# A Perceiver block on one core: rounding the next context block on POOL in four instructions of 448 elements or in one of 1792

## The chip, the core and the metric

The kernel runs on one core of a Trainium2 chip. A core has TensorE (PE, matmuls; its weight loads are shown as PEld), VectorE (DVE), ScalarE (ACT), GpSimd (POOL) and SyncE (SP, which here only issues DMAs). The metric is the device time of one launch in microseconds (us). Each engine takes its own instructions in order; between engines, and between an engine's own dependent instructions, a kernel waits on semaphores.

## The reference

128 latent rows of 256 numbers pass through four layers. Each has a cross attention, a second mixing step and a feed-forward step, each added to x. In layers 0, 2 and 3 the cross attention has the 128 rows as queries and a context of 12544 rows as keys and values, in 16 heads of 16:

```python
x = x + _L0_xattn_ref(_layernorm(x), ctx_1024, mask, q_w, q_b, k_w, k_b, v_w, v_b)
...
q, k, v = split_heads(query @ Wq + bq), split_heads(key @ Wk + bk), split_heads(value @ Wv + bv)
logits = einsum('bhqd,bhkd->bhqk', q, k) / sqrt(DH) + mask
out = einsum('bhqk,bhkd->bhqd', softmax(logits), v)
```

Layer 1 has an attention of another form, whose kernel part (`cross_attention`) the change does not touch. All is float32.

## The kernel before, in words

`cross_attention_turned` (from L667) does the cross attention of layers 0, 2 and 3. Its names in the profile begin with L0x, L2x and L3x. The context is taken in NB = 14 blocks of KB2 = 896 keys; `HALF` is 448 and `DC` = 2 is the number of 128-row chunks of the 256 channels. So a context block in on-chip memory, `ctx`, is 128 partitions x 2 x 896 = 1792 elements each.

To keep float32 accuracy with a faster matmul type (float32r, fp32r in the profile), each matrix is split into a rounded part, HIGH, and the remainder, LOW, and the product is made of HIGH x HIGH, HIGH x LOW and LOW x HIGH. For the context block POOL does this in `split_ctx`: L877 copies `ctx` into `ctx_part[HIGH]`, which rounds it (a CAST in the profile), L878 waits until that is written, and L879 subtracts it from `ctx` to make `ctx_part[LOW]`.

What POOL does in a block b, in its order (L910 to L916): `split_ctx(b + 2)`, which first waits for the load of that context block (`ctx_loaded`), and then for the projections that last read the buffer; `keep_top` (L884) and `take_step` (L890), which wait for the last maxima of block b; `scale_acc` (L898), which waits for ScalarE.

VectorE works in groups: a block has 4 groups of 4 heads, a group 4 waves. For each wave it takes two maxima of scores from PSUM (L1261). After a group, `raise_top` (L1285) joins the maxima of a group, and `split_top` writes them, rounded and remainder, into the query matrix `nat`: L1295 is a copy of 128x4 elements, which rounds, L1297 a subtraction of 128x4 elements with both inputs in on-chip memory. Then come the other maxima, and in the right waves L1221 (the remainder of k), L1272 and L1274 (the last value tile) and L1304 (the accumulator).

TensorE interleaves four things in its written order: maxima of scores (L994), scores (L1007), every fourth wave the transposition of `nat` (`turn_q`, L1016, which waits until L1297 is done: `raised`) with the products of probabilities and values (L1027), and the projection of the next context block (L969 and L975), which waits for the split of that block (`ctx_split`, L958). ScalarE makes exponentials (L1158) and copies.

SP issues the DMAs in one order: for each block the load of the context two blocks on (L778), which waits for the split of the block before (`ctx_split`, L774), then the 24 transfers that lay k out in `k_stack` (L804), which wait for `k_split`.

In the prologue of a layer VectorE normalizes x (L1232, 128x256), while POOL clears buffers (L846, L849, L852; between L849 and L852 it waits for nothing).

Of the kernel before, what the change touches and what calls it, by code (L numbers as in the profile page):

```python
# [15 lines left out]
DC = D // P  # L16
# [7 lines left out]
class Module:  # L24
# [5 lines left out]
    def sb(self, name, shape, dtype=F32):  # L30
        return self.stack.enter_context(self.nc.sbuf_tensor(f"{self.name}_{name}", shape, dtype))
# [4 lines left out]
    def sem(self, name):  # L36

        if name not in self.sems:
            self.sems[name] = self.nc.alloc_semaphore(f"{self.name}_{name}")
        return self.sems[name]  # L40
# [612 lines left out]
HALF = KB2 // 2  # L653
# [9 lines left out]
HIGH, LOW = 0, 1  # L663
# [3 lines left out]
def cross_attention_turned(nc, st, name, w, mask_kind):  # L667

    m = Module(nc, name)
    sb, ps, sem = m.sb, m.ps, m.sem  # L670
# [12 lines left out]
    ctx, ctx_part = sb("ctx", [P, DC, KB2]), sb("ctx_part", [P, 2, 2, DC, KB2], F32R)  # L683
# [51 lines left out]
    def m_done(n):  # L735
        return (n + 1 - (n >= M_O) if n < NB * M_BLOCK else NB * M_BLOCK - (n < NB * M_BLOCK + M_O))
# [25 lines left out]
    with nc.Block() as block:  # L762

        @block.gpsimd
        def _(e):
            clear_last(e, st["last"])
# [74 lines left out]
        @block.gpsimd  # L841
        def _(e):
            e.memset(ones[:], 1.0).then_inc(sem("ones_made"), 1)
            e.wait_ge(sem("ones_made"), 1)
            e.tensor_scalar(minus[:], ones[:], -1.0, None, ALU.mult).then_inc(sem("minus_made"), 1)
            e.memset(nat[:], 0.0).then_inc(sem("nat_set"), 1)  # L846
            e.wait_ge(sem("nat_set"), 1)
            if mask_kind:
                e.memset(nat[:].rearrange("p s (r d) -> p s r d", r=2)[:, :, :, MASK:MASK + 2], 1.0).then_inc(sem("nat_set"), 1)  # L849
            else:  # L850
                e.nop().then_inc(sem("nat_set"), 1)
            e.memset(v[:, :, :, :, HD:VW], 0.0).then_inc(sem("v_set"), 1)  # L852
            e.wait_ge(sem("v_set"), 1)
            e.memset(v[:, :, :, :, HD:HD + 1], 1.0).then_inc(sem("v_set"), 1)
            e.memset(tops[:, 0, :, 2:3], -3e38).then_inc(sem("tops_set"), 1)
            e.memset(acc[:], 0.0).then_inc(sem("acc_zero"), 1)

            def make_mask():
                e.wait_ge(sem("mask_loaded"), 16)
                if mask_kind == "int":  # L860
                    e.tensor_scalar(mask[:], raw[:], 0.0, -BIG, ALU.is_gt, ALU.mult).then_inc(sem("mask_split"), 1)
                else:
                    e.tensor_scalar(mask[:], raw[:], -1e9, None, ALU.mult).then_inc(sem("mask_split"), 1)
                e.wait_ge(sem("mask_split"), 1)
                e.tensor_copy(mask_part[:, HIGH], mask[:]).then_inc(sem("mask_split"), 1)
                e.wait_ge(sem("mask_split"), 2)
                e.tensor_tensor(mask_part[:, LOW], mask[:], mask_part[:, HIGH].bitcast(F32), ALU.subtract).then_inc(sem("mask_split"), 1)

            def split_ctx(b):
                odd = b % 2  # L870
                e.wait_ge(sem("ctx_loaded"), b * 16)
                if b == 2:
                    e.wait_ge(sem("projected"), ITEMS)
                if b > 2:
                    e.wait_ge(sem("pair_x_made"), pair_count(b - 2, PAIRS - 1))
                    e.wait_ge(sem("pair_y_made"), pair_count(b - 2, PAIRS - 1))
                e.tensor_copy(ctx_part[:, odd, HIGH], ctx[:]).then_inc(sem("ctx_high"), 1)  # L877
                e.wait_ge(sem("ctx_high"), b)  # L878
                e.tensor_tensor(ctx_part[:, odd, LOW], ctx[:], ctx_part[:, odd, HIGH].bitcast(F32),  # L879
                                ALU.subtract).then_inc(sem("ctx_split"), 1)  # L880

            def keep_top(b):
                e.wait_ge(sem("raised"), 12 * b + 12)
                e.tensor_copy(tops[:, (b + 1) % 2, :, 2], top[:, b % 2]).then_inc(sem("kept"), 1)  # L884

            def take_step(b):
                e.wait_ge(sem("raised"), 12 * b + 12)
                if b:
                    e.wait_ge(sem("alpha"), b)
                e.tensor_tensor(step[:], tops[:, b % 2, :, 2], top[:, b % 2], ALU.subtract).then_inc(sem("stepped"), 1)  # L890

            def scale_acc(b):
                e.wait_ge(sem("alpha"), b + 1)
                if b:
                    e.wait_ge(sem("m_free"), m_done(m_o_at(b - 1)))
                e.wait_ge(sem("acc_zero"), 1)
                a = acc[:, :, 0:HD + 1]
                e.tensor_tensor(a, a, alpha[:].unsqueeze(2).broadcast_to([P, HX, HD + 1]), ALU.mult).then_inc(sem("scaled"), 1)  # L898

            if mask_kind:  # L900
                make_mask()
            e.wait_ge(sem("v_weights"), 16)
            e.tensor_copy(wv_part[:, HIGH], wv).then_inc(sem("v_weights_high"), 1)
            e.wait_ge(sem("v_weights_high"), 1)
            e.tensor_tensor(wv_part[:, LOW], wv, wv_part[:, HIGH].bitcast(F32), ALU.subtract).then_inc(sem("v_weights_split"), 1)
            e.wait_ge(sem("nat_filled"), 1)
            heads = nat[:].rearrange("q s (r e) -> q (s r) e", r=2)
            e.tensor_copy(heads[:, :, HD:2 * HD].bitcast(F32R), heads[:, :, 0:HD]).then_inc(sem("nat_filled"), 1)
            split_ctx(1)
            for b in range(NB):  # L910
                if b + 2 < NB:
                    split_ctx(b + 2)
                if b + 1 < NB:
                    keep_top(b)
                take_step(b)
                scale_acc(b)  # L916
# [2099 lines left out]
```

## Time and profile before

| | |
|---|---|
| time, median of 3 runs | 2301.52 us (2295.64 to 2306.38) |
| time of the profiled execution | 2303.03 us |
| its span, first to last instruction | 2301.2 us |
| mean granted TensorE clock | 0.996 of full speed |
| TensorE matmuls busy | 2214.2 us, 96% of the span |
| VectorE busy | 1624.9 us, 71% |
| ScalarE busy | 1479.2 us, 64% |
| POOL busy | 412.9 us, 18% |

The profiled execution is one execution, 1.5 us above the median of the runs. Its span goes from the first instruction to the last; its own time is 1.8 us more. Layer 0's cross attention lies at about 4 to 470 us, layer 2's at 1246 to 1706, layer 3's at 1745 to 2205. A busy share is an average over all stages; what a wait is worth is read at the place where it stands.

### The profile page before, as it was taken

The numbers are of one execution on the slowest core, as the hardware profiler recorded it, in microseconds if no ns is written. First come the engines' busy times: TensorE is split into PE (matmuls) and PEld (weight loads), VectorE is DVE, ScalarE is ACT, GpSimd is POOL, SyncE is SP. The second block draws the span as 40 slices with busy tenths as digits, with TensorE's granted clock in tenths as the row PEclk, the third lists the DMA queues.
The fourth block names the chain that finished last, engine by engine and source line by source line (L and its number), as shares of the span: only waits on it lengthen the run. The fifth ranks groups of instructions, "written<-read, shape, count | busy, mean of one in ns | idle before, by whom it ended". The sixth has DMA issues, their size and how long they took to land. (4 is left out here: it accounts for less than half of the span.)

```text
span 2301.2 us, 75514 instructions
## 1 busy us (share of the span) xinstructions
PE 2214.2 (96%) x30421; PEld 1923.9 (84%) x30421; DVE 1624.9 (71%) x3699; ACT 1479.2 (64%) x3183; POOL 412.9 (18%) x356
## 2 busy tenths in 40 slices
PE   8999999988999999999899999999998999999999
PEld 7888888887887878787787888888877888888878
DVE  6887777635777777777665777877735777787732
ACT  3676776734787878787643567667743666777621
POOL 3221222002212121211002222122102222222000
PEclk9999999999999999999999999999999999999999
DMA  7677777375453535352422777777615877777562
GB/s 152 114 129 134 133 117 129 59 223 152 108 134 95 137 93 136 94 133 67 145 89 77 137 125 125 129 130 118 105 47 122 150 120 127 127 129 130 77 229 94
DMA packets 152487, 280.07 MB, mean 122 GB/s; under 512 B 32829, under 2 KB 72078, under 8 KB 152218
## 3 DMA queue, kind: packets, MB, share of 16 engines
q1 hardware_dynamic: 148842, 272.18, 57.3%
q10 hardware_dynamic: 3376, 4.03, 0.6%
q8 instruction: 203, 3.33, 0.6%
q14 instruction: 66, 0.54, 0.1%
HBM read 120.94 MB, written 0.33 MB: 53 GB/s over the span
## 5 line engine op out<-in xcount | busy, mean ns | idle before, releaser
L581 DVE CUSTOM_DVE_ANT_0 L1x_p_s<-L1x_p_s,L1x_mask,L1x_neg_max 128x512 f32<-128x512 f32 (+1 forms) x400 | 288.8, 743 | 55.4 <-PE L1x_p_s L339 53.1
L1261 DVE TENSOR_REDUCE L3x_tops<-L3x_m_bank 128x1 f32<-128x448 f32 x448 | 263.2, 619 | 84.0 <-PE L3x_m_bank L994 81.6
L1261 DVE TENSOR_REDUCE L0x_tops<-L0x_m_bank 128x1 f32<-128x448 f32 x448 | 263.0, 619 | 82.4 <-PE L0x_m_bank L994 79.8
L473 ACT ACTIVATE L1x_prob<-L1x_p_s,L1x_neg_max 128x512 f32<-128x512 f32 (+1 forms) x400 | 274.9, 687 | 68.2 <-DVE L1x_neg_max L581 66.2
L1261 DVE TENSOR_REDUCE L2x_tops<-L2x_m_bank 128x1 f32<-128x448 f32 x448 | 262.9, 619 | 78.0 <-PE L2x_m_bank L994 75.7
L1158 ACT ACTIVATE L0x_prob<-L0x_s_bank 128x512 f32<-128x512 f32 x448 | 220.4, 548 | 88.7 <-PE L0x_s_bank L1007 82.9
L1158 ACT ACTIVATE L3x_prob<-L3x_s_bank 128x512 f32<-128x512 f32 x448 | 220.4, 548 | 88.4 <-PE L3x_s_bank L1007 82.6
L1158 ACT ACTIVATE L2x_prob<-L2x_s_bank 128x512 f32<-128x512 f32 x448 | 220.4, 548 | 87.3 <-PE L2x_s_bank L1007 81.5
L348 PE MATMUL L1x_p_t<-net_ident,L1x_prob 128*128 128x128 f32 x1568 | 239.6, 274 | 13.9 <-ACT L1x_probT L189 11.5
L348 PEld LDWEIGHTS L1x_p_t<-net_ident,L1x_prob 128*128 128x128 f32 x1568 | 190.9, 140 | 56.9 <-ACT L1x_probT L189 23.6
L339 PE MATMUL L1x_p_s<-L1x_k_stack,L1x_q_stack 96*128 96x512 f32 (+1 forms) x400 | 180.7, 453 | 1.8 <-DVE L1x_q_stack L564 1.8
L189 ACT COPY L1x_probT<-L1x_p_t 128x512 f32<-128x512 f32 (+1 forms) x300 | 172.6, 576 | 1.5 <-PE L1x_p_t L348 1.3
L1007 PEld LDWEIGHTS L0x_s_bank<-L0x_q_sub,L0x_k_stack 52*128 52x128 f32 x1568 | 117.4, 187 | 25.1 <-issue 17.6
L1007 PEld LDWEIGHTS L3x_s_bank<-L3x_q_sub,L3x_k_stack 52*128 52x128 f32 x1568 | 117.6, 187 | 24.9 <-issue 17.4
L1007 PEld LDWEIGHTS L2x_s_bank<-L2x_q_sub,L2x_k_stack 50*128 50x128 f32 x1568 | 117.1, 186 | 25.1 <-issue 17.6
L1007 PE MATMUL L0x_s_bank<-L0x_q_sub,L0x_k_stack 52*128 52x128 f32 x1568 | 121.8, 266 | 3.1 <-ACT L0x_prob L1158 3.0
L1007 PE MATMUL L3x_s_bank<-L3x_q_sub,L3x_k_stack 52*128 52x128 f32 x1568 | 121.8, 266 | 3.0 <-ACT L3x_prob L1158 3.0
L1007 PE MATMUL L2x_s_bank<-L2x_q_sub,L2x_k_stack 50*128 50x128 f32 x1568 | 121.7, 266 | 3.0 <-ACT L2x_prob L1158 2.9
L364 PE MATMUL L1x_p_oT<-L1x_probT,L1x_v 128*32 128x128 f32 x3136 | 106.3, 276 | 0.5 <-ACT L1x_probT L189 0.5
L1027 PE MATMUL L0x_s_bank<-L0x_prob,L0x_v 128*32 128x128 f32 x3136 | 98.3, 276 | 0.3 <-ACT L0x_prob L1158 0.3
L269 POOL CAST L1x_ctx_part<-L1x_ctx 128x1024 fp32r<-128x1024 f32 x24 | 25.3, 1054 | 408.0 <-PE L1x_p_proj L327 233.2
L1027 PE MATMUL L2x_s_bank<-L2x_prob,L2x_v 128*32 128x128 f32 x3136 | 97.2, 274 | 0.3 <-ACT L2x_prob L1158 0.3
(825 smaller groups left out, 5592.6 us busy)
## 6 DMA issues: line engine op xcount, KB each, us to landing
L0x_k_stack<-L0x_kT SPq DMA_DIRECT2D x333, 112.0 KB, 4.0
L2x_k_stack<-L2x_kT SPq DMA_DIRECT2D x333, 112.0 KB, 4.0
L3x_k_stack<-L3x_kT SPq DMA_DIRECT2D x333, 112.0 KB, 4.0
L1x_k_stack<-L1x_kT SPq DMA_DIRECT2D x288, 128.0 KB, 2.4
L3f_w<-in_L_ffn_w SPq DMA_DIRECT2D x16, 1024.0 KB, 12.1
L0f_w<-in_L_ffn_w SPq DMA_DIRECT2D x48, 256.0 KB, 6.1
L1x_ctx<-in_ctxT SPq DMA_DIRECT2D x24, 512.0 KB, 4.1
L0x_ctx<-in_ctxT SPq DMA_DIRECT2D x13, 896.0 KB, 6.3
```

What stands on the lines that cost most here:

```text
L189: copy(probT[:, h % PT_RING, 0:nk], p_t[h % T_RING][:, 0:nk]).then_inc(sem(copied(h)), 1)
L269: e.tensor_copy(high, ctx[:, odd, :, 0:nk]).then_inc(sem("ctx_high"), 1)
L339: e.matmul(p_s[h % S_RING][:, 0:nk], q_stack[0:ROWS, h, :], k_stack[0:ROWS, odd, h // 2, 0:nk], start=True, stop=True).then_inc(sem("score ...
L348: i = e.transpose(p_t[h % T_RING][:, t * P:(t + 1) * P], prob[:, h % P_RING, t * P:(t + 1) * P], ident[:])
L364: i = e.matmul(p_oT[VW * s:VW * s + VW, g * P:(g + 1) * P], v[:, odd, t, h, :], probT[:, h % PT_RING, t * P:(t + 1) * P], start=t == 0, st ...
L473: e.activation(prob[:, h % P_RING, 0:nk], p_s[h % S_RING][:, 0:nk], ACT.Exp, bias=neg_max[:, odd, h:h + 1], scale=-1.0).then_inc(sem("expe ...
L581: e.tensor_tensor_reduce(s, s, mask[:, odd, 0:nk], -1.0, neg_max[:, 1 - odd, h:h + 1], ALU.add, ALU.min, neg_max[:, odd, h:h + 1]).then_in ...
L1007: mm = e.matmul(s_bank[s_at(u, r) % RING][:, at * P:(at + 1) * P], k_stack[rows_of(r), b % 2, slot_of(u), t * P:(t + 1) * P], q_sub[rows_o ...
L1027: mm = e.matmul(bank[32 * n:32 * n + VW, 2 * P:3 * P], v[:, b % 2, t, n // 2 * 8 + 2 * j + n % 2, :], prob[:, (2 * q + t // 4) % 3, n, t % ...
L1158: e.activation(prob[:, k % 3, u % 2 * 2 + r, 0:nt, :].rearrange("p t n -> p (t n)"), s_bank[n % RING][:, 0:nt * P], ACT.Exp).then_inc(sem( ...
L1261: e.tensor_reduce(tops[:, b % 2, h, half:half + 1], m_bank[n % RING][:, 0:HALF], AX, ALU.max).then_inc(sem("m_free"), 1)
```

## The change

The rounding copy of L877 is written as four copies, one for each chunk of 128 channels and each half of 448 keys. Each adds one to the semaphore `ctx_high`, so the wait after them counts to 2 x DC x b = 4b instead of b. The subtraction stays one instruction. Blocks 1 to 13 of layers 0, 2 and 3 are concerned, 39 in all; block 0 is split elsewhere (L1189, L1240), and layer 1 has its own code.

```diff
-                e.tensor_copy(ctx_part[:, odd, HIGH], ctx[:]).then_inc(sem("ctx_high"), 1)
-                e.wait_ge(sem("ctx_high"), b)
+                for c in range(DC):
+                    for half in range(2):
+                        keys = slice(half * HALF, (half + 1) * HALF)
+                        e.tensor_copy(ctx_part[:, odd, HIGH, c, keys], ctx[:, c, keys]).then_inc(sem("ctx_high"), 1)
+                e.wait_ge(sem("ctx_high"), 2 * DC * b)
                 e.tensor_tensor(ctx_part[:, odd, LOW], ctx[:], ctx_part[:, odd, HIGH].bitcast(F32),
                                 ALU.subtract).then_inc(sem("ctx_split"), 1)
```

## Rows read from the trace of the kernel before

**Rows 1.** Busy by block: stretch, length, engines' busy us (instructions), clock, DMA share, GB/s; sum of 33.

```profile
65.51:99.82 34.31, 31.12 (x516) 27.33 (x516) 27.37 (x52) 21.18 (x49) 6.68 (x5) 0.95 0.63 108
...
190.53:221.33 30.80, 29.99 (x516) 26.45 (x516) 24.90 (x53) 21.19 (x49) 6.76 (x5) 1.00 0.71 124
221.33:251.29 29.96, 29.79 (x516) 26.36 (x515) 23.71 (x53) 21.19 (x49) 6.76 (x5) 1.00 0.78 132
...
sum 999.48, PE 986.28 PEld 871.61 DVE 796.27 ACT 699.26 POOL 222.82; mean PE 29.89 PEld 26.41 DVE 24.13 ACT 21.19 POOL 6.75
```

**Rows 2.** Line L877 in layer 0: duration in ns min/median/max, first and last start.

```profile
L877 POOL CAST L0x_ctx_part<-L0x_ctx x13: 1677/1678/1683, 20.5 to 380.8; 128x1792 fp32r<-128x1792 f32 x13
```

**Rows 3.** Groups of instructions, L1295 and L1297: busy us, mean ns, idle before.

```profile
L1295 DVE CAST L0x_nat<-L0x_top 128x4 fp32r<-128x4 f32 x56 | 15.5, 277 | 5.8
L1295 DVE CAST L2x_nat<-L2x_top 128x4 fp32r<-128x4 f32 x56 | 13.4, 240 | 6.1 <-DVE L2x_top L1285 0.5
L1297 DVE TENSOR_TENSOR L0x_nat<-L0x_top,L0x_nat 128x4 fp32r<-128x4 f32 x56 | 13.2, 235 | 1.9
L1297 DVE TENSOR_TENSOR L2x_nat<-L2x_top,L2x_nat 128x4 fp32r<-128x4 f32 x56 | 12.4, 222 | 1.9
L1297 DVE TENSOR_TENSOR L3x_nat<-L3x_top,L3x_nat 128x4 fp32r<-128x4 f32 x56 | 10.8, 193 | 1.9
L1295 DVE CAST L3x_nat<-L3x_top 128x4 fp32r<-128x4 f32 x56 | 10.7, 192 | 5.8
```

**Rows 4.** Timeline of VectorE and POOL, 197.5 to 206 us: start us, duration us, instruction.

```profile
198.07 1.57 DVE L1295 CAST L0x_nat<-L0x_top 128x4 fp32r<-128x4 f32 x1
199.68 0.17 DVE L1297 TENSOR_TENSOR L0x_nat<-L0x_top,L0x_nat 128x4 fp32r<-128x4 f32 x1
...
197.94 1.68 POOL L877 CAST L0x_ctx_part<-L0x_ctx 128x1792 fp32r<-128x1792 f32 x1 [5.41 <-DMA L0x_ctx<-in_ctxT]
199.69 4.05 POOL L879 TENSOR_TENSOR L0x_ctx_part<-L0x_ctx,L0x_ctx_part 128x1792 fp32r<-128x1792 f32 x1
```

**Rows 5.** The same timeline, 71 to 79 us.

```profile
73.05 0.17 DVE L1295 CAST L0x_nat<-L0x_top 128x4 fp32r<-128x4 f32 x1
73.26 3.95 DVE L1297 TENSOR_TENSOR L0x_nat<-L0x_top,L0x_nat 128x4 fp32r<-128x4 f32 x1
...
71.45 1.68 POOL L877 CAST L0x_ctx_part<-L0x_ctx 128x1792 fp32r<-128x1792 f32 x1 [3.94 <-DMA L0x_ctx<-in_ctxT]
73.21 3.98 POOL L879 TENSOR_TENSOR L0x_ctx_part<-L0x_ctx,L0x_ctx_part 128x1792 fp32r<-128x1792 f32 x1
```

**Rows 6.** TensorE's waits in each layer's cross attention: total us, times, longest.

```profile
PE L0x_s_bank L1016 <- DVE L0x_nat L1297: 5.6, 6, 3.0
...
PE L2x_s_bank L1016 <- DVE L2x_nat L1297: 2.4, 5, 0.8
...
PE L3x_s_bank L1016 <- DVE L3x_nat L1297: 1.0, 3, 0.6
```

**Rows 7.** Groups of instructions on POOL: a CAST of 256 elements.

```profile
L908 POOL CAST L0x_nat<-L0x_nat 128x256 fp32r<-128x256 f32 x1 | 0.4, 396 | 2.5 <-DVE L0x_nat L1249 2.5
```

**Rows 8.** Timeline of POOL and VectorE in layer 0's prologue, 3 to 10 us.

```profile
5.62 0.13 POOL L849 MEMSET L0x_nat<- 128x32 f32 x1
5.67 3.08 POOL L852 MEMSET L0x_v<- 128x3584 f32 x1
...
5.58 3.32 DVE L1232 TENSOR_SCALAR L0x_xn<-net_x,L0x_mean_var,L0x_rstd 128x256 f32<-128x256 f32 x1
```

**Rows 9.** Timeline of POOL, TensorE and SP, 1320 to 1350 us; in brackets idle before, and releaser.

```profile
1328.48 0.20 POOL L884 COPY L2x_tops<-L2x_top 128x16 f32<-128x16 f32 x1 [8.25 <-DVE L2x_nat L1297]
...
1331.90 0.41 PE L969 MATMUL L2x_p_proj<-L2x_ctx_part,L2x_wk_part 64*128 64x448 f32 x1
...
1336.09 0.58 SPq L778 DMA_DIRECT2D L2x_ctx<-in_ctxT  x1
```

## The prediction, made before the change was run

> **What bounds the kernel now.** I read the busy times block by block first. Layers 0, 2 and 3 each walk through 14 blocks of 896 keys; the stretches run from one L1285 that ends a block's first group of heads to the same one of the next block. In a quiet block TensorE is busy 29.79 of 29.96 us at full granted clock, so nothing but a wait of TensorE can be won [rows 1]. Then the sum over blocks 1 to 11 of the three layers: 999.48 us, against 33 x 29.96 = 988.68. So 10.80 us are lost in single disturbed blocks; the one from 65.51 us alone takes 34.31 [rows 1].
>
> The second view is the timeline of VectorE and POOL side by side in such blocks. Every block POOL rounds the next context block (L877, 1.68 us) and subtracts (L879, about 4 us); there are 39 of each, 13 per layer [rows 2, 4]. VectorE's L1295 and L1297 (128x4 elements) take 0.17 us. When L1295 starts at 198.07, inside the CAST that runs from 197.94 to 199.62, it takes 1.57 us and ends 0.02 us after the CAST; L1297 then starts at 199.68 and gets in just before the subtraction, at 199.69 [rows 4]. So one of these two instructions is held until POOL's whole instruction is done. I walked through all 168 pairs: 15 are long. In 14 the CAST holds one of the two (first at 50.61 us, last at 1903.72); the other is the block from 65.51: L1297 starts at 73.26, 0.05 after the subtraction, and takes 3.95 us [rows 5]. The totals agree: the six groups are busy 39.6 + 36.4 = 76.0 us where 336 x 0.17 = 57.1 would do [rows 3]. The excess of 18.9 us is 3.8 for the subtraction and 15.1 for the CAST, 1.08 per hit.
>
> Third, who waits: TensorE's L1016 turns what L1297 wrote, and it waited 5.6 + 2.4 + 1.0 = 9.0 us for L1297, 14 times [rows 6]. The block of rows 4 lasted 30.80 us, 0.84 over the quiet one, for a hold of 1.40: some 0.56 us of a hold is absorbed [rows 1, 4]. The hold of 3.78 cost 4.35, more than itself; L1016 waited 3.0 us there, and the granted clock of that block was 0.95 instead of 1.00 [rows 1, 5, 6].
>
> **What all holds cost.** 10.80 us, and two holds of 1.25 us in block 0 of layers 0 and 2 that cost 0.66 each by the same absorption (an estimate): about 12.1 us. The profiled execution took 2303.03 us, so with no hold at all it would take 2303.03 - 12.1 = 2290.9. The median of the three runs is 2301.52, so an ordinary run loses about 10.6; what falls on a CAST differs from run to run, and 2295.64 to 2306.38 would be what that makes.
>
> **The change, part by part.** *The rounding.* One instruction of 1792 elements goes, four of 448 come, 39 times: 117 more instructions. 256 elements take 0.396 us and 1792 take 1.678 [rows 7, 2], a line of 0.83 ns per element and 0.18 us fixed; 448 come to 0.556, four to 2.22. The first of two POOL instructions with no wait between reports 0.13 us from 5.62 and the next starts at 5.67 [rows 8], so some of the fixed part is hidden. Bounds for the four: 1.68 (all of it hidden) and 2.22; I take 2.07, three overlaps of 0.05 less, nearest to the linear value. POOL is then done about 0.4 us later (0 to 0.54).
>
> *Who is late by that.* POOL's own next work, L884, finds it idle for 8.25 us. TensorE's first product with the new block starts at 1331.90, when POOL had been done since 1328.48 - 8.25 = 1320.23: 11.7 us of cover. The next load of context on SP's queue (L778), which waits for the subtraction, is issued at 1336.09 behind the queue's k_stack transfers: 15.9 us of cover [rows 9]. None is late, so POOL's 0.4 us itself costs nothing; without that cover it would be 0.4 a block, 16 us in all.
>
> *The wait.* L878 now waits for a count four times as high, on the same last write; only the subtraction is behind it. One wait before, one after: nothing.
>
> *The holds.* This is all that can be won. Suppose the port that one holds and the other needs changes hands between pieces. L1295, arriving in a piece, waits for its end, 0.26 us in the mean and 0.52 at most; L1297 follows 0.03 us later [rows 4], finds the next piece started, and waits that out, some 0.3 us more than its usual distance. The pair is held 0.3 to 0.8 us, less in the last piece, where L1297 slips in ahead of the subtraction as it does now. With 0.56 absorbed, 0 to 0.25 us a hit is left. Going through the 14 arrivals at pieces of 0.52 us I get 0.6 us, where they cost 12.1 - 4.35 = 7.8. The hit on the subtraction came from an L1295 1.60 us behind the start of the CAST (73.05 against 71.45); there the fourth piece would now hold it and L1297 would slip in, so its 4.35 would go too. But that is one chance in 39 that only moves: a pair that arrives 0.4 us later meets the subtraction instead. I leave half such a hit, 2 us, in the sum.
>
> **Sum.** 2290.9 + 0.6 + 2 = 2293.5; I say **2294** us, 7.5 below the median (-0.33%). Bounds: 2291 with no hit on the subtraction, 2298 with one more.
>
> **Rivals.**
>
> *The four pieces hold like one (slower).* The place is the boundary between two pieces that have no wait between them. VectorE gets in between L877 and L879, but there POOL waits for a semaphore [rows 4]. The one row without such a wait is in layer 0's prologue: VectorE's L1232 starts at 5.58, POOL's L849 ends about 5.75, and L1232, 3.32 us long, is done only at 8.90, after L852 has ended at 8.75; it was not let in between L849 and L852 [rows 8]. If POOL goes on to the next piece in that way, a hold lasts to the end of all four, up to 0.54 us longer than now. Each of 14 hits costs up to 0.54 more (less where part is absorbed): 7.8 becomes 14.5, plus 6.7. On the profiled execution the lost hit on the subtraction gives 4.35 back, on another it doesn't: 2301.5 + 2.3 to 2301.5 + 6.7, about 2306. It decides as soon as VectorE is refused at two boundaries in a row; one refusal is enough to make most of it, since both instructions need the port. Against it: L849 writes only 32 elements, VectorE's request may have come when L852 was already there; and an instruction is released before its reported end, as L1295 started at 73.05 and was not held though that CAST ended at 73.13.
>
> The Trainium skill has a sentence on each side. "GPSIMD Engine Reference", section "2.1 Instruction dispatch", says that consecutive Pool instructions are no barrier between its cores: each core begins the next as soon as its share is done; by that, some core always has the port, and the sum would be this rival's 2306. "SBUF — State Buffer", section "Who interferes with whom", says that whoever issues first keeps the shared pair for the whole instruction; by that the piece is the unit and the sum is 2294. The trace agrees with the second for single instructions [rows 4] and decides nothing about a row of them.
>
> *The hold goes but the time stays (no change).* L1016 would wait for something else at that moment. For: each wait on L1297 is under 1 us but one. Against: quiet blocks last 29.96 us with all the other waits in them. Time 2301.5, in its usual range.
>
> *More hits on the subtraction (slower).* One costs 4.35 us. If the moved window meets three more, that is 13 us: 2294 + 13 = 2307. Against: its window only moves by 0.4 us, and its tail meets pairs that it holds for less than the absorbed 0.56.
>
> **How the numbers follow.** Forecast 0.52, pieces that hold like one 0.33, no change 0.08, more hits on the subtraction 0.07. The forecast alone gives 2291 to 2298. The range must take in most of the first rival: 2290.5 to 2307. 0.5%, 11.5 us, is about what a measurement of this kernel can tell from no change: below 2290.0 lies under even the floor of 2290.9, so faster by more is 0.07; slower, above 2313.0, needs the first or last rival at its worst: 0.04; within 0.5%: 0.89.
>
> **What would show it.** In the changed profile L877 stands 156 times at about 0.5 us; L1295 and L1297 have no time over 0.75 us except by L879; L1016's wait on L1297 falls from 9.0 to under 2 us (or to that of one hit on the subtraction); blocks stand at 29.96 to 30.2. The first rival is right if holds of 1.5 to 2.2 us stand there, ending with the fourth piece. I am wrong in the floor if quiet blocks are no longer 29.96.

## The result, and the profile after

| | before | changed |
|---|---|---|
| median of 20 runs | 2306.53 us | 2298.24 us |
| lowest and highest | 2292.14 to 2322.53 | 2291.23 to 2306.13 |
| profiled execution | 2303.03 | 2299.02 |
| its span | 2301.2 | 2297.2 |

The ratio is 0.9963, 95% interval 0.9948 to 0.9978: 0.37% faster, clear of no change and within the half percent. 2294 us and 0.33% were forecast. The time lies in the range of 2290.5 to 2307, and 0.24 us above the 2291 to 2298 that the forecast alone gave. The 20 runs of before have a median 5 us above that of the three runs that stood ahead of the prediction, so the two gains compare better than the two times.

First the busy times by block, as in [rows 1]; here blocks 5 to 7 of layer 0 (the first is the one that lasted 30.80 there) and the sum over the same 33 blocks of the three layers.

```profile
185.39:215.37 29.98, 29.81 (x516) 26.39 (x516) 23.82 (x52) 21.18 (x49) 7.15 (x8) 1.00 0.74 127
215.37:245.35 29.98, 29.81 (x516) 26.38 (x516) 23.69 (x52) 21.18 (x49) 7.15 (x8) 1.00 0.77 131
245.35:275.33 29.98, 29.81 (x516) 26.38 (x516) 23.93 (x52) 21.18 (x49) 7.14 (x8) 1.00 0.73 127
...
sum 990.84, PE 984.46 PEld 870.71 DVE 787.98 ACT 698.84 POOL 235.76; mean PE 29.83 PEld 26.39 DVE 23.88 ACT 21.18 POOL 7.14
```

999.48 have become 990.84. Over 33 quiet blocks (988.68) that is 2.16 us where it was 10.80. POOL is busier, 7.14 us a block instead of 6.75, and nobody pays for it: a quiet block lasts 29.98 us here, 29.96 in a second profile of the same kernel (below).

Next the timeline of VectorE and POOL at a meeting of the two, to be read beside [rows 4]. All lines have moved down by three: L1298 is the old L1295, L1300 the old L1297, L882 the subtraction; the view merges the four pieces into one row.

```profile
1485.41 0.57 DVE L1298 CAST L2x_nat<-L2x_top 128x4 fp32r<-128x4 f32 x1
1486.01 0.46 DVE L1300 TENSOR_TENSOR L2x_nat<-L2x_top,L2x_nat 128x4 fp32r<-128x4 f32 x1
...
1485.39 2.07 POOL L880 CAST L2x_ctx_part<-L2x_ctx 128x448 fp32r<-128x448 f32 x4 [5.53 <-DMA L2x_ctx<-in_ctxT]
1487.54 4.04 POOL L882 TENSOR_TENSOR L2x_ctx_part<-L2x_ctx,L2x_ctx_part 128x1792 fp32r<-128x1792 f32 x1
```

The pieces take 2.07 us, from 1485.39 on, so they begin about 0.5 us apart. L1298 comes 0.02 us behind the start and ends at 1485.98, some 0.08 us behind the first boundary; L1300 ends at 1486.47, as much behind the second. Together they are held 0.69 us, the longest hold by the rounding in this profile; the meeting in [rows 4] was a hold of 1.40. The line of the rounding itself, beside [rows 2], shows the pieces at the forecast length:

```profile
L880 POOL CAST L0x_ctx_part<-L0x_ctx x52: 556/560/568, 19.8 to 376.8; 128x448 fp32r<-128x448 f32 x52
```

TensorE's waits for L1300, beside [rows 6]:

```profile
PE L0x_s_bank L1019 <- DVE L0x_nat L1300: 0.8, 3, 0.4
...
PE L2x_s_bank L1019 <- DVE L2x_nat L1300: 0.2, 1, 0.2
...
PE L3x_s_bank L1019 <- DVE L3x_nat L1300: 1.6, 2, 1.4
```

2.6 us in 6 waits, where it was 9.0 in 14. What is left stands behind the subtraction, which is still one instruction. The same timeline, in block 0 of layer 2:

```profile
1289.49 2.27 DVE L1298 CAST L2x_nat<-L2x_top 128x4 fp32r<-128x4 f32 x1
...
1287.72 4.00 POOL L882 TENSOR_TENSOR L2x_ctx_part<-L2x_ctx,L2x_ctx_part 128x1792 fp32r<-128x1792 f32 x1
```

L1298 is held 2.10 us, to the end of the subtraction at 1291.72. Of the 168 pairs six are held by a subtraction, for 0.13 to 2.10 us; before it was one.

The profiled executions differ by 4.0 us, the cross attentions by more. From the first to the last L1285 (now L1288) of the three layers it is 415.95 + 410.30 + 409.59 = 1235.84 us before, and 408.63 + 408.85 + 410.09 = 1227.57 after, 8.3 less. Some 4 us came back elsewhere, 3.6 of them behind the last such instruction of layer 3, where the change touches nothing; that stretch took 119.3 us here, 115.7 before and 115.6 to 117.8 in the profiles of the other runs, so I take it for an accident of this execution.

### The profile page after: what moved, and what is told of

Same layout as the page of the kernel before. It is cut to its first block and busy times, and to the rows that moved or that the text cites. A ratio compares the mean times of both kernels' runs of the same rounds, so it can differ in the third digit from the quotient of the medians.

```text
span 2297.2 us, 75631 instructions
## 1 busy us (share of the span) xinstructions
PE 2214.9 (96%) x30421; PEld 1925.0 (84%) x30421; DVE 1619.0 (70%) x3699; ACT 1478.1 (64%) x3183; POOL 428.6 (19%) x473
## 5 line engine op out<-in xcount | busy, mean ns | idle before, releaser
L1264 DVE TENSOR_REDUCE L3x_tops<-L3x_m_bank 128x1 f32<-128x448 f32 x448 | 262.6, 619 | 84.8 <-PE L3x_m_bank L997 82.5
L1264 DVE TENSOR_REDUCE L0x_tops<-L0x_m_bank 128x1 f32<-128x448 f32 x448 | 262.6, 619 | 82.9 <-PE L0x_m_bank L997 80.9
L1264 DVE TENSOR_REDUCE L2x_tops<-L2x_m_bank 128x1 f32<-128x448 f32 x448 | 262.7, 619 | 79.5 <-PE L2x_m_bank L997 77.0
```

Source lines behind the costliest of these rows:

```text
L1264: e.tensor_reduce(tops[:, b % 2, h, half:half + 1], m_bank[n % RING][:, 0:HALF], AX, ALU.max).then_inc(sem("m_free"), 1)
```

## The experiments

The theory: one VectorE instruction of the pair and POOL's instruction exclude each other, a hold lasts to the end of POOL's instruction, and pieces let VectorE in between. The first rival: four pieces hold like one. The second: the holds are not what costs the time.

Where a context block happens to land beside a pair is chance, and the chance changes from run to run. So the meetings were forced. POOL waits, before it rounds, for a fixed step of VectorE in the same block; the wait stands before blocks 2 to 13 of the three layers, 36 in all. The meeting for block b falls into block b - 2. In the profiles the first one of a layer (in block 0) often comes at another place; the other 33 are held as intended, nearly all for the same time. The edit in the first run, on the kernel before:

```diff
                     e.wait_ge(sem("pair_y_made"), pair_count(b - 2, PAIRS - 1))
+                if b > 1:
+                    e.wait_ge(sem("raised"), 12 * b - 17)
```

`raised` counts L1285, L1295 and L1297 of each group; 12b - 17 is L1285 of the third group of block b - 2. The ratios below are to the kernel before on the same chip.

### One CAST, four pieces, two pieces, at the same forced meeting

One CAST (e1_collide_one):

> One rounding CAST of 1792, but POOL waits before it for the L1285 of the block's third group, so in 36 blocks the CAST starts just where L1295 and L1297 come. If a VectorE instruction is held until POOL's whole instruction is done: each of the 36 pairs held about 1.5 us, about 0.56 absorbed, some 0.9 to 1.0 us each: 33 to 36 us above a kernel without holds, about 22 us above the kernel before (ratio 1.01), and TensorE's L1016 waits about 0.6 us in 36 blocks. If the holds are not what costs the time (rival): the same as the kernel before.

Measured: 2323.92 us, ratio 1.0077 (1.0059 to 1.0096). Its timeline and one of its blocks:

```profile
326.34 1.55 DVE L1299 TENSOR_TENSOR L0x_nat<-L0x_top,L0x_nat 128x4 fp32r<-128x4 f32 x1
...
326.19 1.68 POOL L879 CAST L0x_ctx_part<-L0x_ctx 128x1792 fp32r<-128x1792 f32 x1 [13.13 <-DVE L0x_top L1287]
```

```profile
280.19:311.05 30.86, 30.04 (x516) 26.35 (x516) 24.91 (x52) 21.20 (x49) 6.74 (x5) 1.00 0.71 125
```

The rounding copy of the pair still slips in ahead of the CAST, the subtraction of the pair is held 1.38 us, and the block takes 30.86: 0.90 us paid, 33 times. The kernel is 31.0 us above the run without a split (e4, 2292.9, below), where 33 to 36 were expected for 36 meetings. TensorE's L1018 waits about 0.5 us for the pair in each block; where the rest goes is in the section on what a hold costs.

Four pieces (e2_collide_four; the same wait in the changed kernel):

> The same wait before the four pieces of 448, so the collision is forced in 36 blocks too. If the port changes hands between pieces: pairs held 0.3 to 0.8 us, almost all absorbed, 0 to 0.2 us each: 0 to 7 us above a kernel without holds, about 8 us below the kernel before (ratio 0.996) and about 30 us below the run with one CAST. If four pieces hold like one (rival): holds of 2 us, 1.4 us each, 50 us above a kernel without holds (ratio 1.017).

Measured: 2293.57 us, ratio 0.9947 (0.9928 to 0.9967).

```profile
319.14 0.43 DVE L1302 TENSOR_TENSOR L0x_nat<-L0x_top,L0x_nat 128x4 fp32r<-128x4 f32 x1
...
318.99 2.08 POOL L882 CAST L0x_ctx_part<-L0x_ctx 128x448 fp32r<-128x448 f32 x4 [13.13 <-DVE L0x_top L1290]
```

```profile
303.86:333.84 29.98, 29.81 (x516) 26.38 (x516) 23.86 (x53) 21.20 (x49) 7.16 (x8) 1.00 0.72 128
```

The hold ends with the first piece: 0.26 us, and the block takes 29.98. With the meeting the same, 30 us of difference come from the pieces alone. "Four hold like one" is refuted, and so is "the holds cost nothing".

Two pieces of 896 (e5_collide_two):

> Two CASTs of 896, started at the same forced place as in the collisions with one and with four pieces. By the theory of pieces and an absorbed half microsecond: L1297 comes some 0.15 us after a piece of about 1.0 us begins and is held 0.65 to 0.8 us, of which 0.1 to 0.3 us is paid: 4 to 10 us above the kernel without holds, about 5 us below the kernel before (ratio 0.998), between the run with four pieces (hold 0.26) and the run with one (hold 1.38). If the loss grew in proportion to the hold, with nothing absorbed: half of what one CAST pays, 16 us above the kernel without holds.

Measured: 2300.62 us, ratio 0.9981 (0.9966 to 0.9996).

```profile
320.29 0.80 DVE L1300 TENSOR_TENSOR L0x_nat<-L0x_top,L0x_nat 128x4 fp32r<-128x4 f32 x1
...
320.13 1.81 POOL L880 CAST L0x_ctx_part<-L0x_ctx 128x896 fp32r<-128x896 f32 x2 [13.15 <-DVE L0x_top L1288]
```

```profile
304.98:335.10 30.12, 29.95 (x516) 26.35 (x516) 24.16 (x53) 21.19 (x49) 6.90 (x6) 1.00 0.73 126
```

Held 0.63 us, paid 0.16. A loss in proportion to the hold would have been about 0.4. The block is the better measure here than the median: the profiled execution also has a block of 33.69 us without a hold (block 0 of layer 3), in which TensorE waits 4.18 us for the transfers of `k_stack`.

### The floor

The same wait two steps later (`12 * b - 15`, L1297 instead of L1285), with one CAST, so that POOL's 5.8 us fall between two pairs (e3_clear_one):

> One CAST of 1792, but POOL waits before it for the L1297 of the block's third group, so that rounding and subtraction (5.8 us together) fall between two pairs. If holds are the whole loss: no long L1295 or L1297 in those 36 blocks, no wait of L1016 on L1297, about 11 us below the kernel before (ratio 0.995), some 3 us below the changed kernel. If the piece size itself brings the gain (rival): the time of the kernel before.

Measured: 2294.96 us, ratio 0.9958 (0.9940 to 0.9976). Not one of the 168 pairs is held; the six groups beside [rows 3] begin so:

```profile
L1297 DVE CAST L0x_nat<-L0x_top 128x4 fp32r<-128x4 f32 x56 | 9.7, 173 | 5.8
...
L1299 DVE TENSOR_TENSOR L0x_nat<-L0x_top,L0x_nat 128x4 fp32r<-128x4 f32 x56 | 9.4, 169 | 1.9
```

So a whole instruction at the right moment does the work of four at any moment: what counts is the hold, not the size of the piece.

Almost no split at all (e4_no_split):

```diff
-                e.tensor_copy(ctx_part[:, odd, HIGH], ctx[:]).then_inc(sem("ctx_high"), 1)
+                keys = slice(0, KB2 if b == 1 else 2)
+                e.tensor_copy(ctx_part[:, odd, HIGH, :, keys], ctx[:, :, keys]).then_inc(sem("ctx_high"), 1)
...
```

> Leaves out nearly all of the rounding and the subtraction: for blocks 2 to 13 POOL rounds and subtracts 2 elements per chunk. The floor by a second way: if the holds are all that the split costs, the same as the kernel in which the split falls between two pairs, within 2 us, about 11 us below the kernel before (ratio 0.995). If POOL's time or the port costs something beyond the holds of L1295 and L1297: clearly lower than that one.

Measured: 2292.9 us, ratio 0.9948 (0.9929 to 0.9968). 2.1 us under the run before it, with intervals that overlap; its 33 blocks sum to 988.74, that one's to 988.96, and to 988.68 if each were 29.96. In the blocks POOL's split costs nothing but its holds. What the profiled execution of e3 has more lies in block 0, and not in a hold (last section).

### The subtraction

The change leaves the subtraction whole, and the holds that are left stand behind it. In the changed kernel POOL was made to wait for the maxima of the tenth wave of the block (`m_free`), so that L1295 falls into the subtraction (e6_collide_sub_one):

> Four rounding pieces and one subtraction, as in the changed kernel, but POOL starts when the maxima of the tenth wave of the block are taken, some 3.8 us ahead of L1295, so that L1295 meets the middle of the subtraction in 36 blocks. If the subtraction holds as the CAST did: holds of 2.0 to 2.5 us, 1.4 to 2.0 us paid each, 50 to 70 us above the kernel without holds (ratio 1.02). If the pieces of the rounding were enough (rival): no more than the changed kernel.

Measured: 2321.92 us, ratio 1.0080 (1.0059 to 1.0100).

```profile
357.75 1.49 DVE L1300 CAST L0x_nat<-L0x_top 128x4 fp32r<-128x4 f32 x1
359.28 0.17 DVE L1302 TENSOR_TENSOR L0x_nat<-L0x_top,L0x_nat 128x4 fp32r<-128x4 f32 x1
...
355.18 4.03 POOL L884 TENSOR_TENSOR L0x_ctx_part<-L0x_ctx,L0x_ctx_part 128x1792 fp32r<-128x1792 f32 x1
```

```profile
95.85:126.66 30.81, 30.04 (x516) 26.37 (x516) 24.83 (x53) 21.18 (x49) 7.14 (x8) 1.00 0.73 126
```

The place was missed by 0.9 us: L1295 (here L1300) came 4.7 us behind POOL's start, not 3.8, and was held 1.32, not over 2. The price fits: blocks of 30.81, 0.85 paid, 33 times 28.1 us; 2321.92 is 29.0 above the floor of 2292.9.

The same, with the subtraction in four pieces too (e8_collide_sub_four_forced):

```diff
-                e.tensor_tensor(ctx_part[:, odd, LOW], ctx[:], ctx_part[:, odd, HIGH].bitcast(F32),
-                                ALU.subtract).then_inc(sem("ctx_split"), 1)
+                for c in range(DC):
+                    for half in range(2):
+                        keys = slice(half * HALF, (half + 1) * HALF)
+                        i = e.tensor_tensor(ctx_part[:, odd, LOW, c, keys], ctx[:, c, keys],
+                                            ctx_part[:, odd, HIGH, c, keys].bitcast(F32), ALU.subtract)
+                i.then_inc(sem("ctx_split"), 1)
```

> As the forced meeting with the subtraction, but the subtraction in four pieces. Holds of 0.6 to 1.6 us in 36 blocks, 0.1 to 1.0 us paid each: 5 to 36 us above the kernel without holds, more than 20 us below the run with one subtraction.

Measured: 2329.74 us, ratio 1.0107 (1.0085 to 1.0130): 8 us more than with one subtraction, where 20 less were expected.

```profile
359.61 0.83 DVE L1304 CAST L0x_nat<-L0x_top 128x4 fp32r<-128x4 f32 x1
360.48 1.06 DVE L1306 TENSOR_TENSOR L0x_nat<-L0x_top,L0x_nat 128x4 fp32r<-128x4 f32 x1
...
357.06 4.46 POOL L887 TENSOR_TENSOR L0x_ctx_part<-L0x_ctx,L0x_ctx_part 128x448 fp32r<-128x448 f32 x4
```

```profile
344.51:375.55 31.04, 30.04 (x516) 26.36 (x516) 25.09 (x53) 21.19 (x49) 7.57 (x11) 1.00 0.72 123
```

The pieces begin 1.1 us apart. L1304 is held 0.66 to the end of the third; L1306, dependent on it, finds the fourth begun and is held 0.89 more. Behind one subtraction, already past its middle, the first waited 1.32 and the second slipped through. A pair pays once per instruction, so pieces are no use when the rest of the whole is shorter than the rest of a piece plus one more piece.

To test that, one of the two was taken out of the conflict, with all else as in that run (e9_sub_four_one_lock):

```diff
-                e.tensor_copy(columns(q, HIGH).bitcast(F32R), t).then_inc(sem("raised"), 1)
+                e.tensor_reduce(columns(q, HIGH).bitcast(F32R),
+                                tops[:, b % 2, h:h + 4, :].rearrange("q (p r) n -> q p r n", p=2), AX,
+                                ALU.max).then_inc(sem("raised"), 1)
```

> The forced meeting with the subtraction in four pieces once more, but the rounded maxima (L1295) are written by a second TENSOR_REDUCE from the maxima of the group, a kind of instruction that no run showed held. If a pair pays twice, once for each of its two held instructions: only L1297 is left, held to the end of one piece, 0.3 to 0.7 us instead of 1.55, blocks at 29.96 to 30.2 instead of 31.04, ratio about 0.996 instead of 1.011. If the pieces of the subtraction are simply no use (rival): holds of 1.3 us or more, blocks at 30.8.

Measured: 2291.86 us, ratio 0.9934 (0.9913 to 0.9955).

```profile
319.84 0.17 DVE L1304 TENSOR_REDUCE L0x_nat<-L0x_tops 128x4 fp32r<-128x12 f32 x1
320.05 0.62 DVE L1308 TENSOR_TENSOR L0x_nat<-L0x_top,L0x_nat 128x4 fp32r<-128x4 f32 x1
...
317.29 4.46 POOL L887 TENSOR_TENSOR L0x_ctx_part<-L0x_ctx,L0x_ctx_part 128x448 fp32r<-128x448 f32 x4
```

```profile
304.75:334.71 29.96, 29.79 (x516) 26.36 (x516) 23.96 (x52) 21.19 (x49) 7.58 (x11) 1.00 0.71 127
```

The TENSOR_REDUCE passes in 0.17 us in the middle of the subtraction, the other is held 0.45, and the block pays nothing. (In one of the 33, at 109.69 us, it came just behind the start of a piece, was held 0.96, and the block took 30.43.) 38 us lie between these two runs. It is the fastest kernel of the study, by its median under both kernels of the case, though its interval does not separate it from the other runs without paid holds.

Without a forced place, rounding and subtraction both in four (e7_collide_sub_four):

> No forced place: rounding in four pieces and the subtraction in four pieces too (448 each, about 1.05 us). The part that the change leaves whole, treated in the same way. L1295 waits for the end of a piece, at most 1.05 us, L1297 for the next, so a pair that meets the subtraction is held 0.5 to 1.9 us and pays at most 1.3, where the changed kernel's longest hold was 2.1. Expected 1 to 3 us below the changed kernel, ratio to the kernel before 0.995; if the subtraction's holds cost nothing in the changed kernel (rival): its ratio, 0.996.

Measured: 2296.37 us, ratio 0.9969 (0.9955 to 0.9983), no better than the changed kernel's 0.9963. The longest hold fell from 2.10 to 1.63 us, and two such pairs (at 350.00 and 2111.70 us) still cost 1.1 us each. The expected 1 to 3 us are not there; the interval could not have shown so little.

### The changed kernel once more

> The changed kernel itself, for what is left in it and a second profile: every hold behind the CAST under 0.75 us and paid with less than 0.2 us, holds behind the whole subtraction up to 3 us and paid with the hold less 0.47 us. Sum of what is paid: 1 to 6 us; ratio 0.996.

Measured: 2296.71 us, ratio 0.9958 (0.9938 to 0.9979). The longest hold by the rounding is 0.68 us. One meeting is the one of [rows 5], a pair split by the start of the subtraction:

```profile
1780.06 0.17 DVE L1298 CAST L3x_nat<-L3x_top 128x4 fp32r<-128x4 f32 x1
1780.27 3.83 DVE L1300 TENSOR_TENSOR L3x_nat<-L3x_top,L3x_nat 128x4 fp32r<-128x4 f32 x1
...
1780.08 4.00 POOL L882 TENSOR_TENSOR L3x_ctx_part<-L3x_ctx,L3x_ctx_part 128x1792 fp32r<-128x1792 f32 x1
```

That block takes 32.81 us, in layers 0 and 2 of the same run 28.34 and 28.35: 4.5 us. Nearly all that the changed kernel loses here, 5.9 us, is this one meeting and the next (1.40 us held, 0.85 paid). So two expectations failed: up to 3 us of hold were expected and 3.66 came, and they were to be paid with 0.47 less, 3.2 us, and cost 4.5. The hold of [rows 5], 3.78 us for 4.35, is of the same kind. TensorE stood still for 3.0 us there and for 2.8 here, and behind that its granted clock was at the lower of its two levels (0.50 of full speed) for some 3 us. The first two lines are from the kernel before, behind the wait of [rows 6], the third from this run:

```profile
77.36:78.50 1.14, 1.14 (x14) 0.78 (x18) 1.14 (x3) 0.00 (x0) 0.00 (x0) 0.50 0.06 14
78.50:79.50 1.00, 1.00 (x28) 0.92 (x24) 1.00 (x3) 0.00 (x0) 0.00 (x0) 0.50 0.00 0
...
1785.25:1786.25 1.00, 1.00 (x27) 1.00 (x23) 0.44 (x1) 0.00 (x0) 0.00 (x0) 0.50 0.81 153
```

A hold of this length is thus paid twice, in the wait and in the clock behind it.

### What a hold costs

| run | held, us | block, us | paid | 33 blocks above 988.68 | median above 2292.9 |
|---|---|---|---|---|---|
| four pieces (e2) | 0.26 | 29.98 | 0.02 | 1.2 | 0.7 |
| one lock (e9) | 0.45 | 29.96 | 0.00 | 0.6 | -1.0 |
| two pieces (e5) | 0.63 | 30.12 | 0.16 | 6.2 | 7.7 |
| subtraction (e6) | 1.32 | 30.81 | 0.85 | 28.3 | 29.0 |
| one CAST (e1) | 1.38 | 30.86 | 0.90 | 30.2 | 31.0 |
| subtraction in four (e8) | 1.55 | 31.04 | 1.08 | 35.7 | 36.8 |

The last column sets medians from three chips side by side, on which the kernel before took 2305.5 us (e1, e2, e4), 2304.82 (e5, e6, e8) and 2305.72 (e9).

From 0.63 us on, paid is held less 0.47 or 0.48 in every row. It is not only the transposition of `nat` that waits. With two pieces it hardly does (0.2 us, once, in layer 0), and each block pays all the same. TensorE stops one step later, before L1053: that is `turn_out` (L1050 in the kernel before), which stands behind this transposition in the third group of heads only, and by the program waits for `m_free`, a bank of maxima that VectorE has read. TensorE's waits in layer 0, first of e5, then of e1:

```profile
PEld L0x_m_bank L1053 <- issue: 1.9, 11, 0.2
...
PE L0x_s_bank L1018 <- DVE L0x_nat L1299: 6.1, 12, 0.5
...
PEld L0x_m_bank L1052 <- ACT L0x_prob L1160: 3.6, 11, 0.3
```

In e1 some 0.55 at the first place and 0.33 at the second make the 0.9 that are paid. The profile doesn't name VectorE at the second place; the distances do. Two lines of e5, block 7 of layer 0:

```profile
290.88 0.61 DVE L1264 TENSOR_REDUCE L0x_tops<-L0x_m_bank 128x1 f32<-128x448 f32 x1
...
291.61 0.42 PEld L1053 LDWEIGHTS L0x_m_bank<-net_ident,L0x_oT 128*128 128x128 f32 x4 [0.17 <-issue]
```

L1264 is VectorE's next maximum, which stands behind the held pair. L1053 begins 0.12 us after its end, and that distance is the same, 0.12, in the median of the 33 blocks of e5, e6, e1 and e8; in e4, without holds, it is 0.55. So a hold delays VectorE's next maximum as well, and the wait that ends last sets the price. The slack there, 0.43, is about the 0.47 that is not paid.

## Why the prediction was right

**What is lost in holds** (2290.9 without any): right in kind, 1 to 4 us too low. The two runs without holds, e3 and e4, have medians of 2294.96 and 2292.9, and e9, in which next to nothing is paid, 2291.86, all with quiet blocks of 29.96. That runs differ only by what falls on a CAST was not borne out: outside of the three cross attentions (first to last L1285) the profiled executions take 1063.5 to 1069.7 us, and a layer's first block has two lengths without any hold (last section).

**The range** was no test of the mechanism. It took in most of the first rival (2306), and the kernel before came out 5 us above the median that the forecast started from; that 2298.24 lies so near to 2294 is in part luck. What tells the forecast from its rival is the length of the holds and the forced meetings.

**The pieces**: 0.56 us each and 2.07 together, as forecast; POOL's later end cost nobody anything, as forecast. The copy in four cost some 15 us of POOL's time in all (0.39 more per block) and none that the kernel's time shows.

**The hand-over between pieces** was the step in most doubt (0.52 for it), and it held: VectorE gets in at a boundary without a semaphore wait. Of the two sentences of the Trainium skill, the one of "SBUF — State Buffer", section "Who interferes with whom", is the one that decides: the piece is the unit that holds. That the cores do not wait for each other between instructions ("GPSIMD Engine Reference", section "2.1 Instruction dispatch") may be so, but it does not keep VectorE out of a row of such copies: the pieces start before the reported end of the one before, and L1302 was done 0.43 us after it came, with three pieces still to run. The prologue's row that spoke for the rival [rows 8], with memory fills in place of copies, was not tried: that normalization still takes 3.32 us in the changed kernel. What is shown holds for rows of copies and of subtractions.

**What a hit on the rounding still costs**, 0 to 0.25 us: right, with two sizes off. The forced holds are paid less 0.47 or 0.48, not 0.56. They all stand in the third group of heads, where `turn_out` waits too; the meeting of [rows 4] stands in the second, and so does the changed kernel's of 1.40 us for 0.85, which is 0.55 less. The prediction looked at L1016 alone. And 0.69 us was the longest hold, below the 0.8.

**The hits on the subtraction** were the term that was mis-sized. I left 2 us for them, half a meeting. The changed kernel's first profile has six, of which four are paid: 0.8 and 0.5 in layer 0, and in block 0 of layers 2 and 3 some 1.3 each, together about 4 us; the second has 5.3 in two. The rival "more hits on the subtraction" was therefore partly true in each run, without making the kernel slower. With 5 us there instead of 2 the sum would have been 2296.5; medians of 2298.24 and 2296.71 were measured.

**L1016's wait** was to fall under 2 us, or to that of one meeting with the subtraction; it fell to 2.6 us, in 6 waits, because there were more such meetings than one.

## What to carry to other kernels

When two engines exclude each other per instruction, count what a hold costs only beyond the cover that the waiting side has; here 0.47 us, and pieces that keep the hold under that are free. Look for the cover at every step that waits for the held engine, not only at the reader of the held instruction: here the next one decided. The longest holds cost more than themselves, because TensorE's clock fell behind them. Two dependent instructions behind the same hold pay piece by piece, so cutting helps only as long as the rest of a piece and one more piece are shorter than what is left of the whole; it is worth more to give one of the two a form that is not held, or to start the long instruction at a place where nobody comes. To price such an accident, force it: one added wait turned meetings that came by chance, 11 us in the profile before, into 31 us in every run.

## What the runs showed that I had not expected

A finer subtraction was slower than a whole one, 2329.74 against 2321.92 us, at the same forced place.

The second group of heads in a layer's first block takes 6.95 us in some executions and 8.50 in others, with no hold in it. The busy times of that stretch, in the run with no holds and in the one with no split:

```profile
1276.67:1285.17 8.50, 7.70 (x84) 7.07 (x82) 6.04 (x15) 5.18 (x13) 0.00 (x0) 0.80 0.83 217
```

```profile
1278.51:1285.46 6.95, 6.16 (x81) 5.40 (x79) 6.03 (x14) 5.03 (x12) 0.02 (x1) 1.00 0.90 228
```

The granted clock is 0.80 in the first and 1.00 in the second. It was the slow kind in layers 0 and 3 of the kernel before, in all three layers of the run with one CAST between the pairs (three times 1.55 us in its profile; by the medians it stands 2.1 us over the run with no split), in one layer of the changed kernel, and in none of the run with no split. What TensorE did before it looks the same in both (in the first group it is busy 5.82 of 6.70 us and 5.84 of 6.71, at a clock of 1.00), so why the clock falls stays open, and it is worth up to 4.6 us a run.
